# Two copies moved from ScalarE to GpSimd, and the first half's output product, statistics and gate placed one tick earlier

## The chip, the core and the metric

The kernel runs on one core of one Trainium2 chip. A core has TensorE (PE, matrix products; its weight loads are shown as PEld), VectorE (DVE), ScalarE (ACT), GpSimd (POOL) and SyncE (SP), whose queue issues the transfers (DMAs). Each runs its own program in order, and they meet by semaphores. The metric is the device time of the kernel in microseconds (us); three runs of the kernel before took 719.57, 721.29 and 721.91 us, median 721.29.

## The reference, cut to what matters

Four sequences of 512 tokens with 128 features pass a causal attention layer with 16 heads of 8, and then a gate that picks two of four experts per sequence; each expert is a transformer layer of its own (attention without a mask, feed-forward of 512).

```python
h = _layernorm(x) * (1 + ca) + sa
x = x + ga * _L0_attn_ref(h, ...)          # causal, 16 heads of 8, then Wmix
h = _layernorm(x) * (1 + cb) + sb
x = x + gb * _L0_ffn_ref(h, ...)
# in _L0_ffn_ref (all experts; the kernel runs the two that count):
gate_logits = x.mean(axis=1) @ gate_w.T + gate_b
_, top_idx = jax.lax.top_k(gate_logits, K)                 # K = 2 of E = 4
gate_weights = jax.nn.softmax(gate_logits, axis=-1)
expert_outs = vmap(_encoder_layer)(x, ...)  # qkv, attention, ow, layernorm, ff, layernorm
return einsum('be,ebsd->bsd', gate_weights * mask, expert_outs)
```

## The kernel before, in words

The work is twelve units of attention: units 0 to 3 (kind "A") are the causal layer of the four sequences, units 4 to 11 (kind "B") the two chosen experts of each sequence. A unit has 16 heads over 512 tokens and takes 16 ticks of four slots. In each slot TensorE makes one tile of key scores (T, L1015, in `st_ps`, a ring of three buffers), which ScalarE turns into `probs` by an exponential (L829), and one tile of scores (S, L997), of which VectorE takes the row maximum (L1280 in kind A, L1283 in kind B). Once per tick comes the product of probabilities and values (P, L1041). In kind A a tick's tiles are 128 to 512 wide: from tick 0, 4, 8 and 12 on the T tiles shrink (512, 384, 256, 128) and the S tiles grow (128 to 512).

Everything else of a unit is an item with a place (tick, slot) in a table: `EARLY_ITEMS` (normalise, q and k of the unit after next), `LATE_ITEMS` (v, stacks of the next one), `ATTN_ITEMS`, and `POST_ITEMS` (what follows the attention of the unit before). All five engines walk the same table (`walk`), so a place fixes an item's position in every engine's program. An item of kind A's tail, from `opA` on, runs in the four units 1 to 4; `EARLY_ITEMS["A"]` run in the opening (before unit 0) and in units 0 and 1, those of kind B in units 2 to 9. In the opening other places hold (`OPENING_PLACES`).

S tiles and the items' results share four PSUM banks in turn (`Shared`): a user of a bank waits until the one four places before it has been read, by ScalarE (`act_free`) or VectorE (`dve_free`, `max_done`).

The float32 q and k go to the heads' layout as three bfloat16 parts through a scratch in HBM: part 0 is the rounded value, part 1 what the rest rounds to, part 2 the remainder. Item `q` (and `k`) is: TensorE's product (L1080), ScalarE's copy with bias to `q_f` (L905), a second ScalarE copy of the same bank to `q_parts` in bfloat16 (L909), GpSimd's subtraction (L730). Item `q2` is ScalarE's part 1 (L913) and GpSimd's part 2 (L734); `scrq` is SyncE's store of the parts (L519), `stk0` to `stk3` (L506) read them back as stacks. `mx0` to `mx3` split the maxima on GpSimd (L667 to L671), `off0` to `off3` turn them on TensorE (L1050), copy them on ScalarE (L848) and load them as rows of the q stack (L450).

The tail of kind A: `opA` (product L1084, VectorE L1324), `x2` (L1328), statistics `st2` and `ag2` (L1218, L1225), `nm2` and `no2` on GpSimd (L678 to L684, L699), `h2`, `h2T` (turned L1068, evicted by ScalarE L929; SyncE stores x2, h2 and h2T, L607 to L611), `gsum`, `gate` (L1187, L1341 to L1346, and ScalarE's `lexp`, L933), `rank`, `pick`, `sel` on VectorE.

## Time and profile before

| | |
|---|---|
| median of three runs | 721.29 us |
| the profiled execution's own time | 723.26 us |
| its span (first to last instruction) | 721.5 us |
| PE busy | 676.1 us (94%) |
| DVE busy | 523.1 us (73%) |
| ACT busy | 470.3 us (65%) |
| POOL busy | 295.0 us (41%) |
| mean granted clock of PE | 0.984 |
| units 0 to 3, length | 47.3, 47.6, 45.8, 46.9 us |
| units 5 to 9, length | 59.4 us each |

The page's busy share is an average over stages with different limits. A unit's length is read from the first exponential of one unit to that of the next. "Idle before, releaser" tells what ended an engine's wait. The ends of matmuls are modelled and overlap the next one's start, so the starts of two of them tell more than their durations.

### The profile page before, as it was taken

Reading aid. Unit: us, or ns where it says so; the run is one execution under the profiler, and the core shown is the slowest. Engines: PE = TensorE matmul, PEld = TensorE weight load, DVE = VectorE, ACT = ScalarE, POOL = GpSimd, SP = SyncE. Lnnn points to the kernel's source line nnn. Section 1 sums busy time; section 2 is a strip of 40 time slices with the busy share of each in tenths; the row PEclk is TensorE's granted clock in tenths of the full one; section 3 lists DMA queues with packets and bytes.
Section 4 is the critical chain, followed back from the end, with each engine's and each line's share of the span. In section 5 each row is a group of like instructions: output and inputs, shape, how many; then the busy total and the mean of one; then the engine's idle time right before and its main releaser. Section 6 shows DMA issues by size and latency. Waiting matters only on the chain.

```text
span 721.5 us, 12995 instructions
## 1 busy us (share of the span) xinstructions
PE 676.1 (94%) x4218; PEld 291.2 (40%) x4218; DVE 523.1 (73%) x1444; ACT 470.3 (65%) x999; POOL 295.0 (41%) x653
## 2 busy tenths in 40 slices
PE   6789998899999999999999999999999999999995
PEld 3334454454543422434334344343433433433344
DVE  5556776777798689777876876886887687688125
ACT  2246766676675586695676677668678666666742
POOL 7433336234271171172453436418236244342444
PEclk9979999999997999999999999999999999999999
DMA  2772532827437226424415325323361532122010
GB/s 81 188 212 68 184 91 82 247 61 216 105 115 186 61 85 192 133 70 129 135 47 166 99 83 175 91 83 110 89 180 35 166 89 66 35 69 69 2 55 16
DMA packets 81787, 78.76 MB, mean 109 GB/s; under 512 B 6580, under 2 KB 78388, under 8 KB 81720
## 3 DMA queue, kind: packets, MB, share of 16 engines
q1 hardware_dynamic: 81618, 77.90, 37.7%
q8 instruction: 34, 0.56, 0.3%
q14 instruction: 33, 0.27, 0.1%
q10 hardware_dynamic: 102, 0.02, 0.0%
HBM read 44.81 MB, written 32.52 MB: 107 GB/s over the span
## 4 chain that ended last, share of the span: by engine, by line
PE 78%; ACT 6%; DVE 6%; issue 3%; POOL 3%; DMA 2%; SPq 1%; POOLq 0%; DVEq 0%; ACTq 0%
PE pv_ps L1041 22%; PE shared L997 18%; PE st_ps L1015 18%; PE shared L1080 6%; PE shared L1091 4%; ACT probs L829 3%; PE shared L1084 3%; DVE neg_max L1283 2%; PE shared L1074 2%; PE shared L1068 1%; PE st_ps L1018 1%; ACT att_u L840 1%; DVE masked L1280 1%; DMA k_scratch<-k_parts 1%; SPq L532 1%
## 5 line engine op out<-in xcount | busy, mean ns | idle before, releaser
L829 ACT ACTIVATE probs<-st_ps 128x512 f32<-128x512 f32 (+3 forms) x768 | 372.4, 545 | 144.4 <-PE st_ps L1015 99.7
L1283 DVE TENSOR_REDUCE neg_max<-shared 128x1 f32<-128x512 f32 x512 | 327.4, 682 | 76.1 <-PE shared L997 72.2
L1015 PE MATMUL st_ps<-qstk,kstk 75*128 75x512 bf16 (+3 forms) x768 | 259.9, 358 | 14.1 <-ACT probs L829 13.0
L997 PE MATMUL shared<-kstk,qstk 72*128 72x512 bf16 (+3 forms) x752 | 242.0, 360 | 7.2 <-DVE neg_max L1280 2.3
L1041 PE MATMUL pv_ps<-probs,vpad 128*32 128x512 f32 (+3 forms) x1536 | 186.7, 559 | 0.7 <-ACT probs L829 0.7
L1280 DVE CUSTOM_DVE_ANT_0 masked<-shared,mask_q 128x128 bf16<-128x128 f32 (+3 forms) x256 | 114.1, 486 | 44.0 <-PE shared L997 42.1
L997 PEld LDWEIGHTS shared<-kstk,qstk 72*128 72x128 bf16 x752 | 71.9, 98 | 167.9 <-DVE neg_max L1283 71.7
L1015 PEld LDWEIGHTS st_ps<-qstk,kstk 75*128 75x128 bf16 x768 | 75.1, 99 | 89.4 <-ACT probs L829 38.1
L667 POOL CAST max_cols<-neg_max 128x16 bf16<-128x16 f32 x48 | 9.4, 196 | 143.9 <-DVE neg_max L1283 88.5
L1041 PEld LDWEIGHTS pv_ps<-probs,vpad 128*32 128x32 f32 x1536 | 30.4, 108 | 64.8 <-ACT probs L829 34.7
L1018 PE MATMUL st_ps<-mask_k,id_b 128*128 128x128 bf16 x256 | 55.5, 223 | 0.0
L678 POOL TENSOR_SCALAR var_e<-mv 128x4 f32<-128x4 f32 x22 | 5.0, 226 | 110.7 <-DVE mv L1225 110.4
L1091 PEld LDWEIGHTS shared<-w_post,hid 128*128 128x128 f32 x256 | 32.7, 192 | 3.9 <-issue 1.7
L1091 PE MATMUL shared<-w_post,hid 128*128 128x128 f32 x256 | 33.8, 277 | 0.0
L757 POOL TENSOR_TENSOR x_pre<-h_post,rows_post 128x512 f32<-128x512 f32 x8 | 10.1, 1268 | 57.0 <-DMA x_post<-out_x 39.4
L1018 PEld LDWEIGHTS st_ps<-mask_k,id_b 128*128 128x128 bf16 x256 | 25.6, 100 | 11.7 <-issue 2.5
L730 POOL TENSOR_TENSOR q_r<-q_f,q_parts 128x512 f32<-128x512 f32 x12 | 15.1, 1257 | 37.1 <-ACT q_parts L909 37.1
L1080 PE MATMUL shared<-x_T,w_post 128*128 128x512 f32 x56 | 28.8, 595 | 0.0
L1394 DVE TENSOR_TENSOR t<-shared,x 128x128 f32<-128x128 f32 x32 | 9.2, 287 | 26.1 <-PE shared L1091 26.1
L943 ACT ACTIVATE hid<-shared,w_post 128x512 f32<-128x512 f32 x28 | 19.3, 690 | 9.0 <-PE shared L1080 9.0
L1314 DVE RECIPROCAL recip<-shared 128x32 f32<-128x32 f32 x24 | 8.6, 357 | 21.3 <-PE shared L1074 20.4
L679 POOL TENSOR_TENSOR rstd<-var_e,minus_half 128x4 f32<-128x4 f32 x22 | 22.8, 1038 | 1.8
(183 smaller groups left out, 664.2 us busy)
## 6 DMA issues: line engine op xcount, KB each, us to landing
qstk<-q_scratch SPq DMA_DIRECT2D x48, 288.0 KB
kstk<-k_scratch SPq DMA_DIRECT2D x48, 288.0 KB
q_scratch<-q_parts SPq DMA_DIRECT2D x33, 384.0 KB, 3.9
k_scratch<-k_parts SPq DMA_DIRECT2D x33, 384.0 KB, 4.6
w_post<-in_w_exp SPq DMA_DIRECT2D x8, 579.5 KB, 4.9
rows_post<-in_rows_exp SPq DMA_DIRECT2D x8, 384.0 KB, 3.4
w_in<-in_w_exp SPq DMA_DIRECT2D x8, 193.0 KB, 3.1
q_scratch<-q_parts SPq DMA_DIRECT2D x6, 192.0 KB, 4.1
```

The source lines that it names most:

```text
L679: c.link(pool_tt(rstd0[:, i, :], var_e[:, i, :], minus_half[:, :], ALU.pow))
L829: nc.scalar.activation(probs[:, tick % PBUF, slot, lo:S], st_ps[:, (NJ * tick + slot) % RING, lo:S], ACT.Exp, scale=SCALE).then_inc(exp_do ...
L943: nc.scalar.activation(hid[:, c, :], bank(b, name), ACT.Relu, bias=w_post[:, W_POST - 3 - FC + c:W_POST - 3 - FC + c + 1]).then_inc(act_fr ...
L997: nc.tensor.matmul(dst[:, 0:keys], qstk[0:KROWS, h, t * P:(t + 1) * P], kstk[0:KROWS, h, 0:keys], start=True, stop=True).then_inc(s_full, 1)
L1015: ins = nc.tensor.matmul(st_ps[:, i % RING, lo:S], kstk[0:KALL, h, key * P:(key + 1) * P], qstk[0:KALL, h, lo:S], start=True, stop=(b.step ...
L1018: ins = nc.tensor.matmul(st_ps[:, i % RING, lo:lo + P], id_b[:, :], mask_k[:, :], start=False, stop=True)
L1041: ins = nc.tensor.matmul(pv_ps[32 * j:32 * j + 32, lo:S], vpad[:, key, g, j, :], probs[:, s % PBUF, j, lo:S], start=(key == 0 and g % 2 == 0),
L1080: nc.tensor.matmul(bank(b, name), w, src, start=True, stop=True).then_inc(misc_full, 1)
L1084: return lambda t, dst: nc.tensor.matmul(dst, src[:, t * P:(t + 1) * P], w, start=True, stop=True)
L1091: ins = nc.tensor.matmul(bank(b, name)[:, 0:D], hid[:, c, t * P:(t + 1) * P], w_post[:, i:i + D], start=(c == 0), stop=(c == FC - 1))
L1280: ins = v.tensor_tensor_reduce(masked[:, n % BANKS, 0:keys], scores, mask_q[:, S - keys:S], -1.0, -MASKED, ALU.add, ALU.min, found)
L1283: ins = v.tensor_reduce(found, scores, AX.X, ALU.max, negate=True)
```

## The change

ScalarE no longer makes part 0 of q and k, except for the first unit: it makes the float32 copy alone, after waiting that GpSimd has subtracted the unit before, and frees the bank with it. GpSimd makes part 0 by a cast of the float32 copy in SBUF, waits for it, and subtracts as before; SyncE waits for that cast (`first_part`). The wait for the scratch's stores passes from ScalarE to GpSimd. In the tables, `q2`, `k2` and the stores of both kinds take later places, and kind A's tail from `opA` to `sel` takes places about one tick earlier; the three stores of SyncE that stood at `h2T` get a place of their own, `keep`, behind the q and k stores at (14, 2).

```diff
--- before.py
+++ after.py
@@ -79,19 +79,19 @@
 EARLY_ITEMS = {
     "A": [
         (0, 1, "loadA"), (2, 3, "ln1s"), (3, 1, "ln1a"), (4, 0, "nm1"), (5, 2, "no1"), (8, 0, "hT-"), (8, 0, "hT"), (9, 1, "q"),
-        (10, 2, "k"), (11, 2, "q2"), (12, 2, "scrq"), (12, 2, "k2"), (13, 2, "scrk"),
+        (10, 2, "k"), (12, 0, "q2"), (13, 2, "scrq"), (13, 0, "k2"), (14, 2, "scrk"),
     ],
     "B": [
         (2, 0, "loadB"), (6, 0, "q"), (7, 0, "k"), (8, 2, "q2"), (9, 2, "k2"),
-        (10, 0, "scrq"), (11, 0, "scrk"),
+        (13, 1, "scrq"), (14, 0, "scrk"),
     ],
 }
 POST_ITEMS = {
     "A": [
         (0, 1, "loadPA"), (1, 1, "O0-"), (1, 1, "O0"), (2, 1, "O1-"), (2, 1, "O1"), (2, 3, "preA"),
-        (3, 2, "aT-"), (3, 2, "aT"), (5, 1, "opA-"), (5, 1, "opA"), (5, 3, "x2"),
-        (6, 1, "st2"), (6, 2, "ag2"), (6, 2, "nm2"), (8, 0, "no2"), (9, 0, "h2"), (11, 0, "h2T-"), (11, 0, "h2T"), (12, 0, "gsum"),
-        (13, 0, "gate"), (13, 2, "rank"), (14, 0, "pick"), (14, 2, "sel"),
+        (3, 2, "aT-"), (3, 2, "aT"), (4, 1, "opA-"), (4, 1, "opA"), (4, 3, "x2"),
+        (5, 0, "st2"), (5, 2, "ag2"), (5, 3, "nm2"), (7, 3, "no2"), (8, 3, "h2"), (10, 0, "h2T-"), (10, 0, "h2T"), (11, 0, "gsum"),
+        (12, 0, "gate"), (12, 2, "rank"), (13, 0, "pick"), (13, 3, "sel"), (14, 2, "keep"),
     ],
     "B": [
         (0, 2, "loadW"), (1, 0, "loadPB"), (1, 0, "store"), (1, 1, "O0-"), (1, 1, "O0"), (2, 1, "O1-"), (2, 1, "O1"),
@@ -384,6 +384,7 @@
         var_ready = [sem(f"var{i}_ready") for i in range(4)]
         rstd_chain = [sem(f"rstd{i}_chain") for i in range(4)]
         norm_ready = [sem(f"norm{i}_ready") for i in range(4)]
+        first_part = {n: sem(f"{n}_first_part") for n in "qk"}
         rest_ready = {n: sem(f"{n}_rest_ready") for n in "qk"}
         part_ready = {n: sem(f"{n}_part_ready") for n in "qk"}
         split = {n: sem(f"{n}_split") for n in "qk"}
@@ -512,7 +513,7 @@
                     wait(sp, stk_in[g], (v - 1) * 2 * DMA)
                 for i in range(PARTS):
                     if i == 0:
-                        evicted(sp, b.u, name)
+                        sp.wait_ge(first_part[name], v)
                     else:
                         sp.wait_ge((part_ready if i == 1 else split)[name], v + 1)
                     dst = dram[v % 2, :, :, i, :] if name == "q" else dram[v % 2, :, i, :, :]
@@ -601,13 +602,13 @@
                           .then_inc(qb_in, DMA)
                         sp.dma_start(h2_post[:, :, :], tokens(h2_dram[w // TOPK])).then_inc(qb_in, DMA)
                         sp.dma_start(x_post[:, :, :], tokens(out[w // TOPK])).then_inc(qb_in, DMA)
-                elif name == "h2T":
+                elif name == "keep":
                     v = u - 1
                     sp.wait_ge(x2_ready, v + 1)
                     sp.dma_start(tokens(out[v]), x2[:, :, :]).then_inc(a_out, DMA)
                     sp.wait_ge(h2_ready, v + 1)
                     sp.dma_start(tokens(h2_dram[v]), h2[:, :, :]).then_inc(a_out, DMA)
-                    evicted(sp, u, name)
+                    evicted(sp, u, "h2T")
                     sp.dma_start(h2T_dram[v], h2_T[:, :]).then_inc(a_out, DMA)
                 elif name == "store":
                     w = u - 2 - NA
@@ -727,6 +728,12 @@
                     if u == -2 and name == "k":
                         full = first_k
                     evicted(pool, u, name)
+                    if u > -2:
+                        if u == -1:
+                            pool.wait_ge(first_out, LOADS["scr"] * DMA)
+                        wait(pool, scr_out, (u + 2) * LOADS["scr"] * DMA)
+                        nc.gpsimd.tensor_copy(parts[:, 0, :], full[:, :]).then_inc(first_part[name], 1)
+                        pool.wait_ge(first_part[name], u + 2)
                     pool_tt(rest[:, :], full[:, :], parts[:, 0, :], ALU.subtract).then_inc(rest_ready[name], 1)
                 elif name in ("q2", "k2"):
                     rest, parts = (q_r, q_parts) if name == "q2" else (k_r, k_parts)
@@ -901,12 +908,10 @@
                     if v == 0:
                         whole = q_f[:, :] if name == "q" else first_k
                         nc.scalar.activation(whole, bank(b, name), ACT.Identity, bias=bias).then_inc(first_made, 1)
+                        nc.scalar.activation(parts[:, 0, :], bank(b, name), ACT.Identity, bias=bias).then_inc(act_free, 1)
                     else:
-                        nc.scalar.activation(whole[:, :], bank(b, name), ACT.Identity, bias=bias)
-                    if v == 1:
-                        act.wait_ge(first_out, LOADS["scr"] * DMA)
-                    wait(act, scr_out, v * LOADS["scr"] * DMA)
-                    nc.scalar.activation(parts[:, 0, :], bank(b, name), ACT.Identity, bias=bias).then_inc(act_free, 1)
+                        act.wait_ge(rest_ready[name], v)
+                        nc.scalar.activation(whole[:, :], bank(b, name), ACT.Identity, bias=bias).then_inc(act_free, 1)
                 elif name in ("q2", "k2"):
                     rest, parts = (q_r, q_parts) if name == "q2" else (k_r, k_parts)
                     act.wait_ge(rest_ready[name[0]], u + 3)
```

ScalarE in unit 1, ticks 9 to 11 (`q_f` and `k_f` are the float32 copies, `q_parts` part 0, `h_T,h_sum` the eviction of `h2T`, `probs` the exponentials). Before:

```order
L905 ACTIVATE q_f<-shared,cols_a 128x512
L909 ACTIVATE q_parts<-shared,cols_a 128x512
L848 ACTIVATE off_rows<-shared 48x128
L829 ACTIVATE probs<-st_ps 128x384 x2
L829 ACTIVATE probs<-st_ps 128x256 x3
L905 ACTIVATE k_f<-shared,cols_a 128x512
L909 ACTIVATE k_parts<-shared,cols_a 128x512
L829 ACTIVATE probs<-st_ps 128x256
L829 ACTIVATE probs<-st_ps 128x128
```

and now:

```order
L914 ACTIVATE q_f<-shared,cols_a 128x512
L855 ACTIVATE off_rows<-shared 48x128
L836 ACTIVATE probs<-st_ps 128x384 x2
L836 ACTIVATE probs<-st_ps 128x256
L934 ACTIVATE h_T,h_sum<-shared,mod_cols 128x512
L836 ACTIVATE probs<-st_ps 128x256 x2
L914 ACTIVATE k_f<-shared,cols_a 128x512
L836 ACTIVATE probs<-st_ps 128x256
L836 ACTIVATE probs<-st_ps 128x128 x4
```

The two copies to part 0 are gone, and the eviction of `h2T` stands four exponentials further ahead.

ScalarE in unit 1, ticks 12 and 13 (here `q_parts<-q_r` is part 1; `lexp` waits for VectorE's `lsh`). Before:

```order
L829 ACTIVATE probs<-st_ps 128x512 x3
L913 ACTIVATE k_parts<-k_r 128x512
L829 ACTIVATE probs<-st_ps 128x512
L829 ACTIVATE probs<-st_ps 128x384
L848 ACTIVATE off_rows<-shared 48x128
L933 ACTIVATE lexp<-lsh 128x4
L829 ACTIVATE probs<-st_ps 128x384 x3
```

and now:

```order
L836 ACTIVATE probs<-st_ps 128x512
L918 ACTIVATE q_parts<-q_r 128x512
L938 ACTIVATE lexp<-lsh 128x4
L836 ACTIVATE probs<-st_ps 128x512 x3
L836 ACTIVATE probs<-st_ps 128x384
L918 ACTIVATE k_parts<-k_r 128x512
L855 ACTIVATE off_rows<-shared 48x128
L836 ACTIVATE probs<-st_ps 128x384 x3
```

`lexp` stands behind the first of tick 12's exponentials (512 wide) instead of the first of tick 13's, and part 1 of k moved behind tick 12.

SyncE in unit 2 and up to unit 3's start (`q_scratch` and `k_scratch` are the stores of the parts, `qstk` and `kstk` the stacks, `qstk<-off_rows` the rows of the maxima). Before:

```order
L519 DMA q_scratch<-q_parts 384x1x512 x3
L519 DMA k_scratch<-k_parts 128x3x512 x3
L607 DMA out_x<-x 128x4x128
L609 DMA h_scratch<-h 128x4x128
L611 DMA h2T_scratch<-h_T 128x512
L506 DMA qstk<-q_scratch 72x4x512
L506 DMA kstk<-k_scratch 72x4x512
L450 DMA qstk<-off_rows 3x16x128
L506 DMA qstk<-q_scratch 72x4x512
L506 DMA kstk<-k_scratch 72x4x512
```

and now:

```order
L507 DMA qstk<-q_scratch 72x4x512
L507 DMA kstk<-k_scratch 72x4x512
L451 DMA qstk<-off_rows 3x16x128
L520 DMA q_scratch<-q_parts 384x1x512 x3
L520 DMA k_scratch<-k_parts 128x3x512 x3
L608 DMA out_x<-x 128x4x128
L610 DMA h_scratch<-h 128x4x128
L612 DMA h2T_scratch<-h_T 128x512
L507 DMA qstk<-q_scratch 72x4x512
L507 DMA kstk<-k_scratch 72x4x512
```

The stores of unit 4's parts and the three of `keep` stand behind the load of stack 2 and of `off0`'s rows, no longer ahead of them.

## Rows read from the trace of the kernel before

**Rows 1.** Windows: stretch, length, engines busy us (instructions), clock, DMA; units 1, 8.

```profile
87.98:135.53 47.55, 43.35 (x367) 21.84 (x366) 34.50 (x165) 31.06 (x83) 21.51 (x51) 1.00 0.48 135
...
464.10:523.50 59.40, 58.67 (x337) 23.77 (x336) 45.73 (x89) 42.61 (x84) 26.04 (x57) 1.00 0.35 105
```

**Rows 2.** Waits of PE, units 0 to 3: total us, times, longest.

```profile
PE st_ps L1015 <- ACT probs L829: 6.1, 12, 1.2
```

**Rows 3.** Waits of PE, units 5 to 9.

```profile
PE st_ps L1015 <- ACT probs L829: 3.7, 10, 0.6
```

**Rows 4.** Timeline, unit 1, tick 10: start us, us, engine line op [idle before].

```profile
116.97 0.69 ACT L905 ACTIVATE q_f<-shared,cols_a 128x512 f32<-128x512 f32 x1 [1.77 <-PE shared L1080]
...
117.55 0.68 ACT L909 ACTIVATE q_parts<-shared,cols_a 128x512 bf16<-128x512 f32 x1
...
118.81 0.28 PE L1015 MATMUL st_ps<-qstk,kstk 75*128 75x256 bf16 x1 [1.21 <-ACT probs L829]
```

**Rows 5.** Timeline of unit 0, tick 11.

```profile
76.64 0.23 PE L1015 MATMUL st_ps<-qstk,kstk 75*128 75x128 bf16 x1 [0.63 <-ACT probs L829]
```

**Rows 6.** Timeline of the opening, q of unit 1.

```profile
35.60 0.69 ACT L909 ACTIVATE q_parts<-shared,cols_a 128x512 bf16<-128x512 f32 x1 [1.12 <-DMA k_scratch<-k_parts]
...
36.34 0.34 PE L997 MATMUL shared<-kstk,qstk 72*128 72x384 bf16 x1 [1.28 <-ACT q_parts L909]
```

**Rows 7.** Timeline of the opening, unit 0's first two ticks.

```profile
41.37 0.29 POOL L707 COPY vpad<-v_sb 128x128 f32<-128x128 f32 x1
...
41.62 1.15 POOL L734 TENSOR_TENSOR k_parts<-k_r,k_parts 128x512 bf16<-128x512 f32 x1
...
42.72 0.19 POOL L667 CAST max_cols<-neg_max 128x16 bf16<-128x16 f32 x1
42.99 0.22 POOL L668 TENSOR_TENSOR max_r<-neg_max,max_cols 128x16 f32<-128x16 f32 x1
...
43.83 0.29 PE L1050 MATMUL shared<-id_b,max_cols 128*128 128x128 bf16 x1 [1.37 <-POOL max_cols L671]
```

**Rows 8.** One line, L639: duration ns min/median/max, first and last start us.

```profile
L639 POOL CAST id_b<-id_f x1: 291/291/291, 2.3 to 2.3; 128x128 bf16<-128x128 f32 x1
```

**Rows 9.** Timeline of unit 1, tick 11.

```profile
121.85 0.60 PE L1068 MATMUL shared<-id_f,h_n 128*128 128x128 f32 x4
...
123.17 0.80 ACT L929 ACTIVATE h_T<-shared,mod_cols 128x512 f32<-128x512 f32 x1
```

**Rows 10.** Timeline of unit 1, ticks 6 to 8.

```profile
107.96 0.86 DVE L1218 BATCH_NORM_STATS2 stats<-x 128x6 f32<-128x128 f32 x4
...
110.09 0.39 PE L997 MATMUL shared<-kstk,qstk 72*128 72x512 bf16 x1 [0.24 <-DVE neg_max L1280]
```

**Rows 11.** Timeline of VectorE in unit 2, tick 5.

```profile
153.91 0.69 DVE L1328 TENSOR_TENSOR x<-t,x_pre 128x512 f32<-128x512 f32 x1
```

**Rows 12.** Timeline of ScalarE in unit 2, ticks 12 and 13.

```profile
170.27 2.45 ACT L829 ACTIVATE probs<-st_ps 128x512 f32<-128x512 f32 x5 [0.22 <-PE st_ps L1018]
...
173.98 0.20 ACT L933 ACTIVATE lexp<-lsh 128x4 f32<-128x4 f32 x1 [1.13 <-DVE lsh L1346]
```

**Rows 13.** Timeline of unit 2, tick 15.

```profile
178.03 0.39 PE L997 MATMUL shared<-kstk,qstk 72*128 72x512 bf16 x1 [0.35 <-DVE neg_max L1280]
```

**Rows 14.** Timeline of unit 3, its first key-score matmul.

```profile
180.85 0.39 PE L1015 MATMUL st_ps<-qstk,kstk 75*128 75x512 bf16 x1 [0.71 <-DMA qstk<-off_rows]
```

**Rows 15.** Timeline of unit 7, ticks 8 and 9.

```profile
435.31 0.22 POOL L671 TENSOR_TENSOR max_cols<-max_r,max_cols 128x16 bf16<-128x16 f32 x1
...
438.79 0.23 PE L1050 MATMUL shared<-id_b,max_cols 128*128 128x128 bf16 x1
```

**Rows 16.** Windows of TensorE: before unit 4, units 4's and 5's first two ticks.

```profile
216.90:227.10 10.20, 8.76 (x74) 1.00 0.75 211
228.30:238.40 10.10, 10.10 (x40) 0.55 0.62 148
287.60:294.20 6.60, 6.43 (x41) 1.00 0.58 161
```

## The prediction

> **What bounds the kernel now.** I read the windows by unit first. A unit of the second half (unit 8) lasts 59.40 us, with TensorE busy for 58.67 of them at full clock; a unit of the first half (unit 1) lasts 47.55 us and TensorE is busy for 43.35 [rows 1]. So the second half is bound by TensorE's own work, and the first half has room: 4.2 us a unit lie open, and more in short waits that the modelled ends of matmuls cover. Then the waits of TensorE. In units 0 to 3 ScalarE's exponentials make it wait 12 times, 6.1 us in all and up to 1.2 us at once [rows 2]. In units 5 to 9 they cost 3.7 us over five units [rows 3], most of it where a unit's first score matmul waits for all exponentials of the unit before, which no edit touches. That decides where a faster ScalarE can pay: in the first half only.
>
> **The change part by part.** Sums are made against the profiled execution's own 723.26 us and then laid on the median of the three runs, 721.29 us; the profile is some 2 us above it.
>
> *Part 0 leaves ScalarE.* In unit 1, tick 10, ScalarE makes q_f at 116.97 and part 0 at 117.55, and the exponentials that TensorE's next key scores need come behind; TensorE then waits 1.21 us [rows 4]. One copy holds the queue for the distance of two starts, 117.55 - 116.97 = 0.58 us. All of it lies inside that wait, so it falls to 0.63. Unit 0 has the same tick. For k, unit 0 waits 0.63 us in tick 11 [rows 5], again more than 0.58; in unit 1 the wait behind k is shorter and I take 0.3. Sum: 3 x 0.58 + 0.3 = 2.0 us. The other 16 copies, of units 2 to 9, I cost at nothing: there TensorE's own q and k products hide ScalarE, and what the exponentials gain there waits for the next matmul. If that cover were gone they would be worth 0.58 each.
>
> *The casts on GpSimd.* No row has a cast of 512 columns. 16 columns take 0.19 us [rows 7] and 128 take 0.291 [rows 8]; the line through both gives 0.29 + 384 x 0.84 ns = 0.61 us for 512, which I take as it is the same operation. The bounds are 0.19 from below and 1.15 from above, the subtraction with two inputs and the same width [rows 7]. The wait between cast and subtraction is that between two chained GpSimd operations, 42.72 + 0.19 to 42.99 = 0.08.
>
> In the second half the casts add 2 x 0.69 = 1.4 us to GpSimd ahead of the split of the maxima. That split now ends at 435.53 and TensorE turns its result at 438.79 [rows 15]: 3.26 us of slack, more than even 2 x (1.15 + 0.08) = 2.5. Nothing, then.
>
> In the opening the path is tight. TensorE waits 1.37 us at 43.83 for the maxima's split, which starts at 42.72 right behind GpSimd's last part of k [rows 7]. ScalarE made part 0 of q at 35.60, once the first unit's stores had landed [rows 6]; the cast waits for the same landing. From there GpSimd does two casts with their 0.08, two subtractions and two third parts at 1.10 apart (41.62 to 42.72), and three placements of v at 0.25 (41.37 to 41.62): 35.60 + 2c + 0.16 + 4.40 + 0.75 = 40.91 + 2c. k_f comes in time, since its bank is no longer held: TensorE's wait of 1.28 us for part 0 goes [rows 6], though a later transfer takes that back. With c = 0.61 the split starts at 42.13, 0.6 us earlier. With c = 0.19 it gains 1.4, with 1.15 it loses 0.5.
> The Trainium skill (GPSIMD Engine Reference, Elementwise - side-by-side cycle accounting) gives a measured 769 ns for a simple loop over 512 elements; by that estimate the split would start at 42.45 and the gain halve to 0.3. No row here shows such a cast, and the sum keeps 0.6.
>
> *h2T in tick 10.* In unit 1 the four turns of h_n now stand in the wait that is left there. Their row says 0.60 with its modelled end [rows 9]; I take 0.4 us saved. In units 2 to 4 the turns move by a tick too, but the eviction of 0.80 us [rows 9] now meets part 1 of k and the exponentials; the turns' gain in tick 11 and this loss in tick 10 I set against each other, bounds -0.4 to +0.8 a unit.
>
> *Output product and statistics.* VectorE's tail work (product and x2 at 0.69 each [rows 11], statistics 0.86 [rows 10]) now stands where row maxima are short. In unit 1 the waits behind the statistics, 0.24 us and a similar one before it [rows 10], go: 0.4 gained. But tick 5 now holds statistics and aggregation beside 256 wide tiles, and in units 2 to 4, where q's product used to cover it a tick later, I add 0.3 each, 0.9 in all. The bounds are 0 and the 0.86 of the statistics.
>
> *Gate.* Ranking and selection leave ticks 14 and 15, where each maximum is 384 or 512 wide and TensorE waits for VectorE (0.35 us once in unit 2 [rows 13], with smaller ones behind it). I take 0.5 in units 1 to 3 and 0.4 in unit 4: 1.9 gained. Against it, ScalarE idles 1.13 us for the gate's logits, now behind the first exponential of tick 12 instead of tick 13's. In tick 12 it has no room: five exponentials follow one another for 2.45 us without a gap [rows 12]. Part of the idle time was paid before too; I take 0.3 in each of four units, 1.2 lost, bounds 0 and 1.13.
>
> *SyncE.* The q and k stores and x2, h2, h2T now come behind stack 2 and off0's rows. Unit 3's first matmul waited 0.71 us for those rows [rows 14]; 0.5 gained, as other waits end shortly before. Behind the moved stores stand stack 3 and the next tail's inputs, and behind them on GpSimd the sum x_pre, which must be ready a tick earlier now; I count no loss, but it is the place where one could start.
>
> Sum: -2.0 - 0.6 - 0.4 - 0.4 + 0.9 - 1.9 + 1.2 - 0.5 = -3.7 us, so 719.6 for the profiled execution and 721.29 - 3.7 = 717.6 us for the median.
>
> **The rivals.**
>
> *A drop of the clock goes too.* The granted clock falls to 0.5 (1.2 of 2.4 GHz) from about 227 us on. In the 10.2 us before, TensorE was busy for 8.76 [rows 16]. Unit 4's first two ticks take 10.10 us, mostly at half clock; unit 5's, with the same work, 6.60 [rows 16]. So the drop costs 3.5 us, and the change thins out the waits just before it. Against it: those last ticks of unit 3 are bound by VectorE with 512 wide maxima, which stay. With it the time is 717.6 - 3.5 = 714.1.
> The Trainium skill (TensorE: Matmul & The Clock Gate, Why this matters for your kernels) asks to avoid long idle gaps, as one idle window brings the half rate back; by that rule no drop would be due where TensorE is busy for 8.76 of 10.20 us. The trace has one, so the rule does not tell whether it will go.
>
> *The gain passes to the next releaser.* TensorE's waits end with whatever is last; where ScalarE comes earlier VectorE's maxima or a bank may be next. For it: in unit 1 VectorE is busy for 34.50 of 47.55 us and in bursts. Against it: the 1.21 us wait has no second releaser near. If only the opening and two of the 0.58 stay, that is -1.8 and all else cancels: 719.5 to 721.3, middle 720.4.
>
> *Slower: ScalarE is blocked in the thin ticks.* The idle 1.13 us before lexp now falls into the tick of 512 wide exponentials in units 1 to 4, and h2T's eviction of 0.80 beside part 1 of k in units 2 to 4. If neither has cover, that is 4 x 1.13 + 3 x 0.80 = 6.9 us. What ScalarE and the opening give, 2.0 + 0.6 + 0.4 + 0.5, is 3.5, with ticks 5, 14 and 15 evened out: +3.4, 724.7 us. It decides from a mean of (3.5 + 2.2) / 4 = 1.4 us a unit on, out of the 1.7 possible. For it: no gap in tick 12 [rows 12]. Against it: tick 13 has narrower exponentials and TensorE's wide product, so ScalarE catches up.
>
> *The change does not do what it says*, if q_f were overwritten late: ScalarE now waits for the previous subtraction. That is a unit old, so no.
>
> **How the numbers follow.** The forecast at 717.6 has 0.50, the clock's drop gone 0.20 (714.1), the passed-on gain 0.20 (720.4), the blocked ScalarE 0.10 (724.7). A difference under 0.3% (2.2 us, so 719.1 to 723.5) can't be told from none here. The unknown costs move the forecast by about 2 us either way. Of the first case 0.06 falls within 0.3%, of the third 0.05 is faster than that, and of the fourth 0.03 is within: faster 0.69, same 0.24, slower 0.07. The range from 713.0 to 721.8 takes in the first three cases but for their tails.
>
> **What would show it.** In the new profile TensorE's wait in tick 10 of units 0 and 1 should be under 0.7 us; the GpSimd cast near 0.6 us; the first turn of the maxima in unit 0 near 43.2; unit 8 within 0.1 us of 59.4; the waits in tick 15 of units 1 and 2 gone and one new wait in tick 12. The forecast is wrong if units 5 to 9 change, if the casts take over 1 us, or if units 1 to 4 together are not shorter by at least 1 us.

## The result, and the profile after

In six executions of each, the changed kernel takes 715.73 us in the median (714.9 to 717.61), the kernel before 721.6. The ratio is 0.992, with a 95% interval of 0.9891 to 0.9949. Twelve more executions of the changed kernel gave 715.55 us and a ratio of 0.9947 (0.9923 to 0.9970). The forecast was 717.6 us in a range of 713.0 to 721.8. Executions more than 1.5% above the fastest of their kernel are left out of the ratios, means and fits: the kernel before had one in its first six (734.94 us, counted in the median) and three later ones (728.85 to 731.91 us), and gate_stores_old had one of 1114.38 us, at a mean clock of 0.555. The change makes the kernel faster by some 5 us, and the time lies in the range; most of the steps behind it had other sizes than forecast, as the rest shows.

The profiled execution took 715.32 us. The page of the changed kernel, its first part and the row of the granted clock:

```profile
span 713.5 us, 13034 instructions
...
PE 670.9 (94%) x4218; PEld 289.4 (41%) x4218; DVE 525.2 (74%) x1444; ACT 457.4 (64%) x977; POOL 307.4 (43%) x675
...
PEclk9999999999999999999999999999999999999998
```

ScalarE has 457.4 us of work instead of 470.3, GpSimd 307.4 instead of 295.0: that is the moved work. The span is 8.0 us shorter.

The windows by unit (columns as in [rows 1]), for units 0 to 4 and unit 8:

```profile
40.40:84.54 44.14, 40.27 (x331) 18.85 (x332) 29.67 (x137) 28.29 (x76) 16.16 (x40) 0.96 0.48 141
84.54:131.01 46.47, 42.90 (x367) 21.71 (x366) 36.52 (x167) 30.06 (x80) 23.39 (x53) 1.00 0.46 128
131.01:176.12 45.11, 42.00 (x363) 21.18 (x362) 34.58 (x163) 29.48 (x80) 18.56 (x42) 1.00 0.51 140
176.12:224.32 48.20, 44.85 (x362) 21.57 (x361) 39.31 (x131) 29.72 (x80) 18.54 (x42) 1.00 0.50 141
224.32:277.94 53.62, 52.33 (x299) 17.99 (x298) 46.77 (x98) 38.87 (x80) 18.77 (x42) 1.00 0.44 127
456.20:515.60 59.40, 58.67 (x337) 23.76 (x336) 45.75 (x89) 41.45 (x81) 27.18 (x59) 1.00 0.36 105
```

Unit 8 is what it was, 59.40 us with TensorE busy for 58.67 [rows 1]. All of the difference lies ahead of unit 5. Lengths in us:

| | opening | unit 0 | unit 1 | unit 2 | unit 3 | unit 4 | units 5 to 9, each |
|---|---|---|---|---|---|---|---|
| before | 40.64 | 47.34 | 47.55 | 45.81 | 46.91 | 57.66 | 59.39 |
| changed | 40.40 | 44.14 | 46.47 | 45.11 | 48.20 | 53.62 | 59.39 (one 59.50) |

Unit 0 and unit 4 hold most of it, and these are the two units in which the kernel before had TensorE at half rate (1.2 instead of 2.4 GHz). The windows of TensorE in the two profiles, first the half-rate stretch of the opening in the kernel before, then in the changed kernel the half-rate stretch of the opening, the last 10.2 us ahead of unit 4, and unit 4's first two ticks:

```profile
42.80:53.00 10.20, 9.18 (x44) 0.50 0.73 237
```

```profile
44.00:47.40 3.40, 3.40 (x17) 0.50 1.08 372
214.10:224.30 10.20, 8.80 (x64) 1.00 0.69 220
224.60:230.70 6.10, 5.94 (x39) 1.00 0.97 264
```

The stretch at 0.50 was 10.2 us long and is now 3.4. The second stretch, from 227 us on, is not there: unit 4's first two ticks take 6.10 us at full clock instead of 10.10 [rows 16]. And unit 3, which the change was to shorten, is 1.3 us longer. So two things have to be kept apart: how long TensorE ran at half rate, and how long it waited.

The first two rows of what TensorE waited for in units 0 to 3 of the changed kernel (total us, times, longest):

```profile
PE st_ps L1020 <- ACT probs L836: 6.4, 16, 0.7
PE st_ps L1020 <- DMA qstk<-off_rows: 2.1, 2, 1.4
```

ScalarE's longest wait fell from 1.2 to 0.7 us, but there are 16 of them instead of 12, and in all they are 6.4 us instead of 6.1 [rows 2]. The second line was 0.7 us in one wait [rows 14] and is 2.1 us in two, up to 1.4.

### The profile page after: what moved, and what is told of

Same layout as the page of the kernel before. It is cut to its first block, busy times and chain, and to the rows that moved or that the text cites. A ratio compares the mean times of both kernels' runs of the same rounds, so it can differ in the third digit from the quotient of the medians.

```text
span 713.5 us, 13034 instructions
## 1 busy us (share of the span) xinstructions
PE 670.9 (94%) x4218; PEld 289.4 (41%) x4218; DVE 525.2 (74%) x1444; ACT 457.4 (64%) x977; POOL 307.4 (43%) x675
## 4 chain that ended last, share of the span: by engine, by line
PE 74%; DVE 8%; ACT 6%; DMA 4%; issue 3%; POOL 3%; SPq 2%; POOLq 0%; DVEq 0%; ACTq 0%
PE pv_ps L1046 21%; PE st_ps L1020 17%; PE shared L1002 17%; PE shared L1085 6%; PE shared L1096 4%; ACT probs L836 3%; DVE neg_max L1288 3%; PE shared L1089 3%; DMA qstk<-off_rows 2%; PE shared L1079 1%; PE shared L1073 1%; DMA k_scratch<-k_parts 1%; PE st_ps L1023 1%; ACT att_u L847 1%; DMA x_in<-in_x 1%
## 5 line engine op out<-in xcount | busy, mean ns | idle before, releaser
L1020 PE MATMUL st_ps<-qstk,kstk 75*128 75x512 bf16 (+3 forms) x768 | 257.1, 354 | 15.7 <-ACT probs L836 13.0
L1002 PE MATMUL shared<-kstk,qstk 72*128 72x512 bf16 (+3 forms) x752 | 239.4, 356 | 4.4 <-DMA kstk<-k_scratch 1.9
L764 POOL TENSOR_TENSOR x_pre<-h_post,rows_post 128x512 f32<-128x512 f32 x8 | 10.2, 1273 | 58.9 <-DMA x_post<-out_x 40.5
L1319 DVE RECIPROCAL recip<-shared 128x32 f32<-128x32 f32 x24 | 8.6, 357 | 19.1 <-PE shared L1079 18.2
L847 ACT ACTIVATE att_u<-pv_ps 128x512 f32<-128x512 f32 x24 | 14.3, 598 | 11.5 <-PE pv_ps L1046 11.5
```

The source lines that it names most:

```text
L847: nc.scalar.activation(att_u[:, gp, :], pv_ps[:, :], ACT.Copy).then_inc(ev_done, 1)
L1002: nc.tensor.matmul(dst[:, 0:keys], qstk[0:KROWS, h, t * P:(t + 1) * P], kstk[0:KROWS, h, 0:keys], start=True, stop=True).then_inc(s_full, 1)
L1020: ins = nc.tensor.matmul(st_ps[:, i % RING, lo:S], kstk[0:KALL, h, key * P:(key + 1) * P], qstk[0:KALL, h, lo:S], start=True, stop=(b.step ...
```

## How the runs are compared

Single executions of one and the same kernel spread by 6 to 10 us in most kernels. Each gives its span and its mean granted clock, and the two go together. Twice the missing share of the clock, times the span, is the time at half rate. Over 81 executions of the kernel before and 120 of the others, a line fitted within each kernel says that one us at half rate makes the span 0.35 us longer (scatter 0.75 us about the line). That is what the rows gave for the drop at 227 us: 3.5 us for 10.2 us at half rate [rows 16]. With it, each kernel has a span at equal time at half rate, here set to 10 us:

| kernel | executions | mean span | mean time at half rate | span at 10 us of it | against before |
|---|---|---|---|---|---|
| before | 81 | 719.3 | 17.1 | 716.8 | |
| changed (both sets) | 18 | 714.6 | 11.4 | 714.1 | -2.7 |
| casts_only | 12 | 716.1 | 16.5 | 713.8 | -3.0 |
| tables_only | 12 | 718.4 | 13.3 | 717.2 | +0.4 |
| tail_only | 12 | 716.8 | 13.6 | 715.5 | -1.4 |
| gate_old | 12 | 714.2 | 12.4 | 713.3 | -3.5 |
| stores_early | 9 | 713.5 | 15.1 | 711.7 | -5.1 |
| gate_stores_old | 11 | 715.4 | 18.2 | 712.4 | -4.4 |
| keep_early | 6 | 711.9 | 9.5 | 712.1 | -4.7 |
| lexp_late | 12 | 715.3 | 15.4 | 713.4 | -3.5 |
| stores_lexp | 6 | 709.5 | 7.6 | 710.3 | -6.5 |
| cast_twice | 10 | 719.9 | 21.7 | 715.8 | -1.1 |

The fifth column is uncertain by about 0.2 us for 12 executions and 0.3 for 6 (the scatter over the root of their number). The time outside the span is 1.7 to 1.8 us in all. Where waits are given by matmul starts, they are the distance from one matmul's start to the next less what its columns take at the granted clock in rows without a wait, summed over a tick; so short waits are in them that a modelled end covers.

For the changed kernel: the mean span fell by 4.7 us, of which 2.7 us are left at equal time at half rate and 5.6 x 0.35 = 2.0 us are the clock's. The profiles say the same of the first part. Units compared where both have the same clock: opening -0.24, unit 0 -1.14 (46.20 in the kernel with the early stores, which like the kernel before had 10.2 us at half rate there, against 47.34), unit 1 -1.08, unit 2 -0.70, unit 3 +1.29, unit 4 -0.78 (against 54.40 of casts_only, undisturbed there): -2.65 us.

## The experiments

**casts_only and tables_only: the two halves of the change.** The edit of the first, against the changed kernel, in its main lines (the whole table, with kind B's stores, is that of the kernel before, with the three stores as an item of their own where they stood):

```diff
-        (10, 2, "k"), (12, 0, "q2"), (13, 2, "scrq"), (13, 0, "k2"), (14, 2, "scrk"),
+        (10, 2, "k"), (11, 2, "q2"), (12, 2, "scrq"), (12, 2, "k2"), (13, 2, "scrk"),
...
-        (10, 0, "h2T-"), (10, 0, "h2T"), (11, 0, "gsum"), (12, 0, "gate"), (12, 2, "rank"), ...
+        (11, 0, "h2T-"), (11, 0, "h2T"), (11, 0, "keep"), (12, 0, "gsum"), (13, 0, "gate"), ...
```

> Only the two bfloat16 copies of part 0 are moved to GpSimd; every item stands at its tick of the kernel before. Theory A (the time comes from the granted clock, and the thinner ScalarE queue of unit 0 is what shortens the half-rate stretch near 43 us; the moved items only shift waits): the half-rate stretch of the opening is about 3.4 us long instead of 10.2, unit 0 lasts about 44.3 us, TensorE's waits in ticks 10 and 11 of units 0 and 1 fall by 0.58 each, and the median is 716 to 717.5 us, thus most of the 5.6 us. Theory B (the moved items bring the gain, by emptying ticks 14 and 15): 720 to 721 us, with unit 0 still over 46.5 us and the drop at 227 us still there.

The second is the kernel before with the changed kernel's table:

> ScalarE still makes both bfloat16 copies; all items stand at their ticks of the changed kernel. Theory A: the losses that the moved items bring (the first rows of off1 later by SyncE's queue, 0.4 + 0.9 + 1.5 us in tick 3 of units 1 to 3; ScalarE's wait for the gate's logits in tick 12, 0.9 + 1.2 + 1.1 us) are all there, unit 0 stays over 46.5 us, and the median is 720 to 723 us. Theory B: 716 to 718 us, the drop of the clock at 227 us gone.

Measured: casts_only 718.23 us in the median (ratio 0.9954, 0.9929 to 0.9980), tables_only 719.67 us (0.9986, 0.9958 to 1.0014). At equal time at half rate the casts give 3.0 us and the table costs 0.4; together -2.6, and the changed kernel has -2.7, so the halves add. Both medians lie between the two theories' ranges. The waits of casts_only went as theory A said: by the distance of matmul starts, TensorE's waits in ticks 10 and 11 fell from 1.47 and 0.89 us to 0.90 and 0.31 in unit 0 and from 1.47 and 0.44 to 0.89 and 0.09 in unit 1, 2.1 us in all. The matmul of [rows 4], which waited 1.21 us, is in casts_only:

```profile
119.56 0.28 PE L1020 MATMUL st_ps<-qstk,kstk 75*128 75x256 bf16 x1 [0.64 <-ACT probs L836]
```

What theory A said of the clock fell: the profile of casts_only shows the opening's half-rate stretch with 17.1 us, not 3.4, and unit 0 with 49.59 us, not 44.3; its mean time at half rate is 16.5 us against 17.1 before. The thinner ScalarE queue does not shorten the time at half rate.

**changed_again: is the time at half rate a property of the change?** The same program again.

> The changed kernel itself, in twelve more executions beside the kernel before, because so far six of it and thirty of the kernel before are known, and the time at half rate (twice the missing share of the mean granted clock, times the span) was 10.5 us a run in the one and 16.3 in the other. Theory A (about 2 us of the 5.6 us come from less time at half rate, and that was a lucky draw of six executions, not a property of the program): mean time at half rate 12 to 16 us, median 716 to 717.3 us, ratio 0.9935 to 0.996. Theory B (the change itself shortens the time at half rate): 9 to 12 us at half rate, median 715 to 716 us, ratio 0.991 to 0.9935. In both the span at equal time at half rate is 2.3 to 3.3 us under that of the kernel before.

Measured: 715.55 us, 11.9 us at half rate, ratio 0.9947 (0.9923 to 0.9970). The median and the time at half rate are in theory B's ranges, the latter at the edge, and the ratio is in theory A's; with the six first executions it makes 11.4 us in 18 against 17.1 in 81 (single executions scatter by 5 to 6 us, so the difference of 5.6 has a standard error of 1.5). Less time at half rate does go with the changed kernel, but no part of the change could be named for it: casts_only has 16.5 us, tables_only 13.3, and kernels that differ from the changed one in one place lie between 9.5 and 21.7. A single profile tells little of it: executions of the kernel before reach from 6 to 33 us, and 18 of its 81 have a mean clock of 0.992 or more, against 13 of 18 of the changed kernel.

**tail_only: output product, statistics and h2T one tick earlier, alone.** The edit against the kernel before:

```diff
-        (3, 2, "aT-"), (3, 2, "aT"), (5, 1, "opA-"), (5, 1, "opA"), (5, 3, "x2"),
-        (6, 1, "st2"), (6, 2, "ag2"), (6, 2, "nm2"), (8, 0, "no2"), (9, 0, "h2"), (11, 0, "h2T-"), (11, 0, "h2T"), ...
+        (3, 2, "aT-"), (3, 2, "aT"), (4, 1, "opA-"), (4, 1, "opA"), (4, 3, "x2"),
+        (5, 0, "st2"), (5, 2, "ag2"), (5, 3, "nm2"), (7, 3, "no2"), (8, 3, "h2"), (10, 0, "h2T-"), (10, 0, "h2T"), (11, 0, "keep"), ...
```

> The kernel before with only the first half's output product, x2, statistics, normalisation and the transpose of h2 one tick earlier; copies on ScalarE, gate, third parts and stores at their old ticks. By the differences so far, all moved items together are worth +0.3 us at equal time at half rate, of which the gate costs 0.8 and the stores 2.3, so theory A says that this part alone gains 2 to 3 us: 718 to 719 us, with the waits of ticks 7 and 8 of unit 1 (0.80 and 0.63) gone. Theory B (the differences don't add; alone this part is worth the 0.1 us that the prediction gave it, since ScalarE's queue still sets ticks 9 to 11): 720 to 721.5 us.

Measured: 718.53 us (ratio 0.9968, 0.9944 to 0.9992), -1.4 us at equal time at half rate: the median is in theory A's range, the gain lies between the two theories. The windows of TensorE from unit 1's tick 7 to its tick 9, first of the kernel before, then of tail_only, show where most of it is:

```profile
107.58:113.12 5.54, 4.92 (x46) 1.00 0.28 82
```

```profile
106.20:110.49 4.29, 4.29 (x45) 1.00 0.20 51
```

The same two ticks take 4.29 us instead of 5.54. In the kernel before the maxima of these ticks stood behind the statistics [rows 10]; now the statistics are done by then. One such place, in unit 1 alone, is nearly the whole gain. By matmul starts tick 10 also waits 0.4 us less in each of units 1 to 4, where the transpose of h2 now stands, but other ticks of units 1 and 3 wait longer by as much (tick 11 of unit 1 by 0.4, tick 13 of unit 3 by 0.3).

**stores_early and keep_early: SyncE's queue at the start of a unit.** The edit of stores_early, against the changed kernel:

```diff
-        (12, 0, "q2"), (13, 2, "scrq"), (13, 0, "k2"), (14, 2, "scrk"),
+        (12, 0, "q2"), (12, 2, "scrq"), (13, 0, "k2"), (13, 2, "scrk"),
...
-        (10, 0, "h2T-"), (10, 0, "h2T"), (11, 0, "gsum"), ... (13, 3, "sel"), (14, 2, "keep"),
+        (10, 0, "h2T-"), (10, 0, "h2T"), (11, 0, "keep"), (11, 0, "gsum"), ... (13, 3, "sel"),
```

keep_early has its second part alone. The first part is in kind A's list, which runs in the opening and in units 0 and 1: it moves q and k stores ahead of the starts of units 1 and 2 alone. From unit 2 on these stores keep the places of the changed kernel in both runs, so that the nine stores at ticks 11 to 13 of the expectation are true of unit 1 only.

> The changed kernel with the nine stores of a unit (q, k, x2, h2, h2T) issued at ticks 11 to 13, ahead of the rows of off0 and stack 2 as in the kernel before. Theory A (the late stores push the rows of off1 past the point where tick 3's last score product needs them): TensorE's wait in tick 3 of units 1 to 3 falls from 1.14, 1.16 and 1.74 us to 0.2 to 0.8, 2 to 3 us faster than the changed kernel: 713 to 714.5 us. Rival (the traffic itself is late, not the order of its issue; the wait moves to stack 2 or off0 rows at the start of a unit): 715 to 717 us, with over 0.5 us of new wait in ticks 12 to 1.

> The changed kernel with only the three stores of x2, h2 and h2T back behind the transpose of h2 (tick 11); the six stores of q and k stay at ticks 13 and 14. Theory A (SyncE's queue at the unit's start is long by all nine stores, 3.6 us of it by these three, and the rows of off1 need only about 1.5 us of that back): the wait in tick 3 of units 2 and 3 falls from 1.2 and 1.7 us to about 0.3, and of the 2.4 us that the early stores give at equal time at half rate at least 1.5 come: 712.0 to 712.8 us of span. Rival (the q and k stores count, since stack 1 is read from what they write): under 0.7 us, 713.5 to 714.2 us of span.

Measured: stores_early 714.27 us (ratio 0.9921, 0.9887 to 0.9955), keep_early 712.52 (0.9888, 0.9827 to 0.9948). At equal time at half rate they are 2.4 and 2.0 us under the changed kernel; the medians stand the other way round because stores_early drew 15.1 us at half rate and keep_early 9.5. The queue of SyncE in the changed kernel over the start of unit 3:

```profile
174.91 1.14 SPq L520 DMA_DIRECT2D k_scratch<-k_parts  x1
176.09 1.05 SPq L608 DMA_DIRECT2D out_x<-x  x1
177.18 1.20 SPq L610 DMA_DIRECT2D h_scratch<-h  x1
178.42 0.94 SPq L612 DMA_DIRECT2D h2T_scratch<-h_T  x1
179.47 0.72 SPq L507 DMA_DIRECT2D qstk<-q_scratch  x1
180.23 0.75 SPq L507 DMA_DIRECT2D kstk<-k_scratch  x1
181.08 0.48 SPq L584 DMA_DIRECT2D x_post<-in_x  x1
181.61 0.80 SPq L585 DMA_DIRECT2D mod_post<-mod_scratch  x1
182.45 0.81 SPq L451 DMA_DIRECT2D qstk<-off_rows  x1
```

The stores of k, x2, h2 and h2T stand ahead of stack 3, the next tail's inputs, and the rows of off1, which are issued at 182.45. What needs these rows is the first score product of tick 4, so the wait stands at the end of tick 3; from the timeline of the same place:

```profile
186.26 0.38 PE L1002 MATMUL shared<-kstk,qstk 72*128 72x512 bf16 x1
...
188.00 0.39 PE L1020 MATMUL st_ps<-qstk,kstk 75*128 75x512 bf16 x1 [1.35 <-DMA qstk<-off_rows]
188.00 0.45 POOL L746 TENSOR_TENSOR row_t<-row_a,mod_post 128x128 f32<-128x128 f32 x1 [9.87 <-DMA mod_post<-mod_scratch]
```

TensorE and GpSimd wait for two loads of that queue, 1.35 us and 9.87 us, until 188.00. In stores_early the queue at the same place is:

```profile
175.30 1.09 SPq L520 DMA_DIRECT2D k_scratch<-k_parts  x1
176.50 1.07 SPq L507 DMA_DIRECT2D qstk<-q_scratch  x1
177.61 1.10 SPq L507 DMA_DIRECT2D kstk<-k_scratch  x1
178.81 0.47 SPq L584 DMA_DIRECT2D x_post<-in_x  x1
...
179.87 0.81 SPq L451 DMA_DIRECT2D qstk<-off_rows  x1
```

The stores of x2, h2 and h2T, 1.05 + 1.20 + 0.94 = 3.2 us of issue in the changed kernel, stand in it no more. From the start of k's last store to the rows of off1 it takes 4.6 us (175.30 to 179.87) instead of 7.5 (174.91 to 182.45), and the wait for off_rows is gone from the list of what TensorE waits for in units 0 to 3, whose first two rows are:

```profile
PE st_ps L1020 <- ACT probs L836: 6.4, 16, 0.7
PE shared L1055 <- POOL max_cols L672: 1.7, 2, 1.3
```

By matmul starts the wait in tick 3 fell from 1.14, 1.16 and 1.74 us to 0.76, 0.22 and 0.22 in units 1 to 3. keep_early has 1.23, 0.22 and 0.22. So in unit 2 the three stores alone decide it, and the rival that the q and k stores count falls there; in unit 1, ahead of which there are no such stores, the wait falls only with the q and k stores (0.76 instead of 1.14). At the start of unit 3 the two runs have the same order, so the rival was not tested there; that moving the three stores is enough, the 0.22 shows. The order of issue is what changed: the rows of off1 are issued 6.0 and 6.8 us after the first key-score matmul of units 2 and 3 in the changed kernel, 3.6 and 3.8 in keep_early.

**gate_old and gate_stores_old: the gate back at ticks 12 to 14.**

```diff
-        (11, 0, "gsum"), (12, 0, "gate"), (12, 2, "rank"), (13, 0, "pick"), (13, 3, "sel"), (14, 2, "keep"),
+        (12, 0, "gsum"), (13, 0, "gate"), (13, 2, "rank"), (14, 0, "pick"), (14, 2, "sel"), (14, 2, "keep"),
```

> The changed kernel with the gate's five items (sum over tokens, gate, rank, pick, selection) back at ticks 12 to 14. Theory A (the gate in tick 12 holds up ScalarE: its exponentials stand behind lexp, which waits for lsh): TensorE's wait in tick 12 of units 1 to 3 falls from 0.98, 1.34 and 1.17 us to about 0.1, tick 15 gets back 0.3 to 1.2 us a unit; net 1 to 2 us faster than the changed kernel, 714 to 715 us. Rival (tick 15 takes back all, as VectorE's 512 wide maxima bind there): within 0.7 us of the changed kernel, 715 to 716.5 us; or slower if a drop of the clock returns near 225 us (about 719 us).

> The changed kernel with both undone: the gate's items at ticks 12 to 14 and the nine stores of a unit at ticks 11 to 13. Theory A (the two losses are separate: late rows of off1 in tick 3, ScalarE behind the gate's logits in tick 12): the gains add, 2.3 + 0.8 = 3.1 us under the changed kernel at equal time at half rate, 712.5 to 713.7 us; TensorE waits in tick 3 of units 2 and 3 for under 0.3 us and in tick 12 for under 0.2. Rival (one hides the other, since both end in tick 15 where VectorE's 512 wide maxima bind): no faster than with the stores alone, 714 to 715 us, with 1.3 to 1.9 us of wait in tick 15 of units 2 and 3.

Measured: gate_old 715.31 us (ratio 0.9929, 0.9903 to 0.9954), gate_stores_old 717.07 (0.9955, 0.9923 to 0.9987), or 715.39 without its execution of 1114.38 us. At equal time at half rate gate_old is 0.8 us faster than the changed kernel, but gate_stores_old is 0.7 us slower than stores_early. So the rival was right that these don't add, and it shows what the gate is worth: with the rows of off1 on time, the gate a tick forward gains 0.7 us; with the late rows it loses 0.8 (each uncertain by 0.3). The reason is in the waits by tick. With the gate back, tick 12's wait falls in units 1 to 3 (0.98, 1.34 and 1.17 us to 0.43, 0.09 and 0.09), and ticks 13 to 15 and the next unit's start take most of it back (unit 3's tick 15: 1.74 instead of 1.27); but meanwhile SyncE's queue empties, and in tick 3 of unit 3 gate_old waits 0.22 us instead of 1.74, with all stores still late: the rows of off1 are issued 5.1 us after the unit's first key-score matmul instead of 6.8. The moved gate brought TensorE to that load before it had landed. Unit 2 waits 0.22 instead of 1.16 as well, but there gate_old's profile has TensorE at half rate from 133.5 to 136.9 us, just ahead of the load, so that one can't be put down to the gate.

**lexp_late: ScalarE's part of the gate by itself.** One item in the table, and ScalarE's exponential of the logits hung on it:

```diff
+ (12, 2, "rank"), (13, 0, "lexp"), (13, 0, "pick"),
...
-                elif name == "gate":
+                elif name == "lexp":
                     act.wait_ge(lsh_ready, u)
```

> The changed kernel with one instruction moved: ScalarE's exponential of the gate's logits (lexp) stands behind the first exponential of tick 13 instead of that of tick 12; gate, rank, pick and all stores stay. Theory A (the waits of 0.98, 1.38 and 1.18 us in tick 12 of units 1 to 3 come from ScalarE's queue alone): they fall to 0.1 to 0.4, about half comes back in ticks 13 to 15 from VectorE's maxima, and the span at equal time at half rate is 1 to 2 us under the changed kernel's 714.1 us; median 713.5 to 715 us. Rival (VectorE's gate chain itself is late, so its maxima and with them TensorE are): tick 12's waits move to tick 13 and the span stays within 0.5 us.

Measured: 716.95 us (ratio 0.9929, 0.9897 to 0.9962), with 15.4 us at half rate; at equal time at half rate 0.7 us under the changed kernel. Tick 12 in unit 2, ScalarE and the matmul that ends its wait, first in the changed kernel:

```profile
165.67 0.38 PE L1020 MATMUL st_ps<-qstk,kstk 75*128 75x512 bf16 x1
...
167.52 0.20 ACT L938 ACTIVATE lexp<-lsh 128x4 f32<-128x4 f32 x1 [1.25 <-DVE lsh L1351]
...
167.63 1.55 ACT L836 ACTIVATE probs<-st_ps 128x512 f32<-128x512 f32 x3
...
168.26 0.34 PE L1020 MATMUL st_ps<-qstk,kstk 75*128 75x384 bf16 x1 [0.71 <-ACT probs L836]
```

and in lexp_late:

```profile
171.26 1.69 ACT L836 ACTIVATE probs<-st_ps 128x512 f32<-128x512 f32 x3 [0.22 <-PE st_ps L1023]
...
173.01 0.33 PE L1020 MATMUL st_ps<-qstk,kstk 75*128 75x384 bf16 x1
...
174.18 0.20 ACT L938 ACTIVATE lexp<-lsh 128x4 f32<-128x4 f32 x1
```

In the changed kernel ScalarE stands still for 1.25 us ahead of lexp, the exponentials of tick 12 come behind it, and TensorE waits 0.71 us for them. In lexp_late the three wide exponentials follow one another, lexp comes 2.9 us after the first of them (instead of 1.9) and has no wait, nor has the matmul. By matmul starts tick 12's waits are 0.42, 0.50 and 0.39 us, near the 0.1 to 0.4 of theory A, and ticks 13 to 15 give back nothing in unit 1, 0.3 us in unit 2 and 0.8 in unit 3, about half, as it said. The gain of 0.7 us lies between the two theories (1 to 2 us and under 0.5), and the median is above theory A's range, as these executions had more time at half rate.

**stores_lexp: both mends.** The edits of stores_early and of lexp_late together.

> Both mends that leave the gate where the change put it: the nine stores of a unit at ticks 11 to 13 and lexp at tick 13. Theory A (the late rows of off1 and ScalarE's block are separate losses): 1 to 2 us under the kernel with the early stores alone (711.8 us of span at 10 us of half rate), so 710 to 711 us of span and a median of 711.5 to 713.5 us, faster than both kernels of the case. Rival (as with the gate moved back, nothing is added, since ticks 13 to 15 of units 2 and 3 take it back): 711.5 to 712.5 us of span, median 713.5 to 715 us.

Measured: 711.19 us in the median (710.79 to 711.61, six executions), ratio 0.9849 (0.9799 to 0.9899): faster than both kernels of the case. These six had only 7.6 us at half rate, which is worth 3.3 us against the mean of the kernel before; at equal time at half rate it is 6.5 us under that kernel and 3.8 under the changed one. The two mends alone give 2.4 + 0.7 = 3.1, which is no clear difference, as this comparison is uncertain by 0.5. So the two losses are separate. What TensorE still waits for in units 0 to 3:

```profile
PE st_ps L1020 <- ACT probs L836: 4.5, 13, 0.6
PE shared L1055 <- POOL max_cols L672: 2.3, 5, 1.3
```

ScalarE's share is 4.5 us in 13 waits instead of 6.4 in 16.

**cast_twice: what GpSimd's casts cost.** Each of the 22 copies is made twice in a row:

```diff
+                        nc.gpsimd.tensor_copy(parts[:, 0, :], full[:, :]).then_inc(cast_done[name], 1)
+                        pool.wait_ge(cast_done[name], u + 2)
                         nc.gpsimd.tensor_copy(parts[:, 0, :], full[:, :]).then_inc(first_part[name], 1)
```

> The changed kernel with each of the 22 GpSimd copies to bfloat16 made twice, one after the other. Each second copy adds 0.61 + 0.08 us to GpSimd. The prediction's view: units 5 to 9 stay at 59.4 us, since GpSimd has 3.26 us of slack ahead of the turn of off3 and this takes 2 x 1.38 = 2.8 of it; in the opening the split of the maxima comes 1.4 us later (43.9 instead of 42.5), and with it TensorE: 1.2 to 1.6 us slower than the changed kernel. Rival (GpSimd's copies share the path in the first half as well, through the parts that the stores wait for): 3 us or more slower, with units 1 to 3 over 0.5 us longer each.

Measured: 719.6 us (ratio 1.0008, 0.9972 to 1.0044), with 21.7 us at half rate, and 1.7 us over the changed kernel at equal time at half rate. The first turn of the maxima in unit 0 comes at 44.55 (43.59 and 43.52 in the two profiles of the changed kernel), and unit 8 is untouched:

```profile
44.55 0.29 PE L1058 MATMUL shared<-id_b,max_cols 128*128 128x128 bf16 x1 [1.45 <-POOL max_cols L673]
```

```profile
467.20:526.60 59.40, 58.67 (x337) 23.76 (x336) 45.76 (x89) 41.49 (x81) 28.52 (x60) 1.00 0.37 105
```

From the first cast to the split the chain of the opening is 1.36 us longer (35.56 to 43.44, against 35.96 to 42.48), as expected; the turn is only 1.0 us later, since the stores before it landed 0.4 us earlier in this profile. The 59.40 us with 28 us of GpSimd work in them confirm the slack that the prediction read from [rows 15]. Units 1 and 2 are within 0.2 us of the changed kernel's, so that rival falls too. Units 3 and 4 can't be read: this profile had 23.9 us at half rate there.

## Why the prediction came out as it did

The terms of the sum, beside what the runs gave at equal time at half rate:

| step | forecast | measured | from |
|---|---|---|---|
| part 0 off ScalarE, and the opening | -2.6 | -3.0 | casts_only |
| h2T, output product, statistics | +0.1 | -1.4 | tail_only |
| gate | -0.7 | -0.7 | stores_early against gate_stores_old |
| SyncE's order | -0.5 | +2.4 | changed against stores_early |
| sum | -3.7 | -2.7 | changed against before |
| less time at half rate | a rival, -3.5 | -2.0 | mean of 18 and 81 executions |

*Part 0.* Right in place and size: the waits of ticks 10 and 11 fell by 2.1 us (forecast 3 x 0.58 + 0.3 = 2.04), and the distance of two starts of ScalarE [rows 4] was the right price of a copy there: the wait of 1.21 us became 0.64, where 0.63 was forecast.

*The casts.* A cast takes 0.61 us, as forecast, but the two figures that the prediction gives (0.19 and 0.291 us) make a line of 0.90 ns a column and 0.64 us; its 0.84 ns fits 0.196 us, the mean of the 16 column casts in the whole profile. So the sum as written does not give its result:

```profile
L735 POOL CAST q_parts<-q_f 128x512 bf16<-128x512 f32 x11 | 6.7, 609 | 12.0 <-DMA k_scratch<-k_parts 7.6 <-ACT q_f L914 4.3
```

The Trainium skill (GPSIMD Engine Reference, Elementwise - side-by-side cycle accounting) has 769 ns for a simple loop over 512 elements; the measured 0.61 us is a fifth less and decides.

*The opening.* The chain from landing to split was right to 0.01 us, but it starts where the stores land:

```profile
35.96 0.61 POOL L735 CAST q_parts<-q_f 128x512 bf16<-128x512 f32 x1 [7.57 <-DMA k_scratch<-k_parts]
...
42.48 0.19 POOL L668 CAST max_cols<-neg_max 128x16 bf16<-128x16 f32 x1
...
43.59 0.23 PE L1055 MATMUL shared<-id_b,max_cols 128*128 128x128 bf16 x1 [1.35 <-POOL max_cols L672]
```

The cast starts at 35.96, not at 35.60 [rows 6], and 35.96 + 2 x 0.61 + 5.31 = 42.49 is the split's 42.48. So TensorE's first turn came 0.24 us earlier than 43.83 [rows 7], not 0.6. In casts_only the same chain starts at 35.24 and the turn is at 42.88. A landing moves by such amounts between executions, which the prediction held fixed. TensorE's wait of 1.28 us for part 0 [rows 6] went, as forecast, and was taken back: the one for `kstk` behind it grew from 0.9 to 1.9 us.

*h2T, product and statistics.* The sign was missed: a loss of 0.1 us was forecast and 1.4 were gained. The gain forecast for unit 1 (0.4) was read off one wait of 0.24 us [rows 10] and its neighbour, while the maxima behind them had made the whole of ticks 7 and 8 late by 1.25 us. The loss forecast for tick 5 of units 2 to 4 (0.9) is not there: by matmul starts, ticks 4 and 5 of units 2 and 3 wait 0.1 us more in tail_only than before. And the eviction of h2T costs nothing in tick 10 of units 2 to 4: these ticks wait 0.4 us less.

*Gate.* The net of -0.7 is what the runs show where nothing else is late, but its two terms were both too small: with the early stores the moved gate adds 0.6, 1.3 and 1.1 us of wait to tick 12 of units 1 to 3, not 0.3, and takes 0.9 to 1.2 us from ticks 13 to 15 of units 2 and 3 and another 0.5 from the start of the unit behind, while ticks 13 to 15 of unit 1 wait 0.5 us longer. That the net is right to 0.1 us is luck. The rival of the blocked ScalarE was thus right in mechanism. Its price of 4 x 1.13 was too high: putting lexp behind the exponentials gets back 0.7 us, with the early stores 1.4.

*SyncE.* This is the step that failed most. The prediction took 0.5 us for the rows of off0 and counted no loss for what stands behind the moved stores, though it named the place. The loss is 2.4 us, in the wait for off1's rows at the end of tick 3 of units 2 and 3. The gain does not hang on the order either: with the three stores early again, TensorE has no wait for off0's rows. The loss could have been worked out: three stores of 0.94 to 1.20 us of SyncE's time each were moved from tick 11 past the end of the unit, and the rows of off1 stand behind them.

*The clock.* The rival said that the drop at 227 us goes, for 3.5 us. In both profiles of the changed kernel it is gone, and of the ten other runs' profiles only cast_twice has one there (216.8 to 240.6 us). But these two executions had a mean clock of 0.995, which 4 of 81 executions of the kernel before reach too. The price of a drop was right: unit 4's first two ticks took 10.16 us with it and 6.64 in casts_only, which has the same table, so 3.5 us. The picture of one drop that goes or stays was not: it is a spread from execution to execution whose mean came down by 5.6 us, worth 2.0. TensorE was busy for 8.80 of the 10.20 us ahead of unit 4, as it was for 8.76 of 10.20 before [rows 16], and the one was followed by full clock, the other by half. The longest stop between two of its matmuls in that stretch was 0.24 us in the changed kernel and 0.91 in the kernel before:

```profile
225.26 0.39 PE L997 MATMUL shared<-kstk,qstk 72*128 72x512 bf16 x1 [0.91 <-DVE neg_max L1283]
```

The rule of the Trainium skill cited in the prediction (TensorE: Matmul & The Clock Gate, Why this matters for your kernels) is to avoid long idle gaps, as one idle window brings the half rate back. It does not account for this drop, which came with no gap over 0.91 us in the stretch ahead of it; the measurement decides. What in the change lowers the mean is open.

*Rivals not met.* The passed-on gain (719.5 to 721.3) did not happen: the waits of ticks 10 and 11 had no second releaser. That the change would not do what it says was excluded by the cast at its place in the trace.

The time of 715.7 us lies 1.9 us under the forecast: 2.0 us of clock more, 1.0 us of other gain less, and 0.9 us between medians of few executions and these means. Inside the 1.0 stand errors of -0.4, -1.5 and +2.9 us that partly cancel, so the total is closer than its steps, by luck. Of the signs that the prediction named, the cast's time, unit 8, the wait of tick 10 and the new wait in tick 12 came as said; the first turn of the maxima (43.59, not 43.2) and tick 15 of unit 1, whose wait fell by only 0.3 us, did not.
